# Weaving the output projection of one token group into the attention of the next

## What was changed

- The projection of group g - 1 is no longer a step of its own: its 64 pieces of four matmuls (one tile, four heads) are issued after the quads of group g, spread evenly (`fill_range`): two a quad in group 1, one and a third in group 2, one in group 3. They go tile by tile into one PSUM bank of their own, `w_ps`. Only the projection of group 3 stays at the end, in eight banks (`fin`).
- To make room in PSUM there are two pairs of score banks, not three: the scores of a quad wait for the exponentials of the quad before. The values get two banks (`o_ps`), read by the normalisation directly, so the copy to `osb` goes.
- x and gate have eight buffers, loaded five tiles ahead; the result is written over x and stored from there, and a load waits for the store of the tile eight places earlier.
- The gate tiles of the feed-forward part (`gout`) have eight buffers, not two.
- The loads of keys, values, relations and the first queries move from SyncE's queue to ScalarE's, where they are issued during the second half of the feed-forward part.

```diff
--- before.py
+++ after.py
@@ -35,7 +35,10 @@
 N_PIECE = P_O + 64
 NQK = 8 + 32
 NUNIT = NQK + 12
-STEPS = (("a", 0), ("a", 1), ("w", 0), ("a", 2), ("w", 1), ("a", 3), ("w", 2), ("w", 3))
+NGO = 8
+NXW = 8
+AHEAD = 5
+NQUAD = 16 * (1 + 2 + 3 + 4)
 
 
 def _ap(h, off, dims):
@@ -44,6 +47,20 @@
 
 def quads_before(g, h):
     return 16 * sum(gg + 1 for gg in range(g)) + h * (g + 1)
+
+
+def fill_range(g, q):
+
+    if g == 0:
+        return 0, 0
+    n = 16 * (g + 1)
+    return 64 * q // n, 64 * (q + 1) // n
+
+
+def fill_tile(g, q):
+
+    a, b = fill_range(g, q)
+    return 16 * (g - 1) + b // 4 - 1 if b > a and b % 4 == 0 else None
 
 
...
@@ -145,18 +162,16 @@
         vsb = at("vsb", 16, [128, NTT * 512], BF16)
         rkn = at("rkn", 32, [128, 8 * 512], BF16)
         rks = at("rks", 40, [128, 4 * 1024], BF16)
-        qg = at("qg", 48, [128, 16 * 512], BF16)
-        rqn = [at("rqn0", 176, [128, 8 * 512], BF16), at("rqn1", 88, [128, 8 * 512], BF16)]
-        rqs = [at("rqs0", 198, [128, 4 * 512], BF16), at("rqs1", 96, [128, 4 * 512], BF16)]
-        pt = at("pt", 100, [128, 3 * 2048], BF16)
-        ob = at("ob", 112, [128, 2 * NH * 512], BF16)
-        osb = at("osb", 144, [128, 2 * 512], F32)
-        ssb = at("ssb", 148, [128, 2 * 512], F32)
-        rcp = at("rcp", 152, [128, 2 * 512], F32)
-        xw = at("xw", 156, [128, 4 * 512], F32)
-        gw = at("gw", 164, [128, 4 * 512], BF16)
-        wtmp = at("wtmp", 168, [128, 2 * 512], F32)
-        yw = at("yw", 184, [128, 4 * 512], F32)
+        qg = [at("qg0", 56, [128, 8 * 512], BF16), at("qg1", 88, [128, 8 * 512], BF16)]
+        rqn = [at("rqn0", 48, [128, 8 * 512], BF16), at("rqn1", 96, [128, 8 * 512], BF16)]
+        rqs = [at("rqs0", 180, [128, 4 * 512], BF16), at("rqs1", 104, [128, 4 * 512], BF16)]
+        pt = at("pt", 108, [128, 3 * 2048], BF16)
+        ob = at("ob", 120, [128, 2 * NH * 512], BF16)
+        ssb = at("ssb", 152, [128, 2 * 512], F32)
+        rcp = at("rcp", 156, [128, 2 * 512], F32)
+        wtmp = at("wtmp", 160, [128, 2 * 512], F32)
+        xw = at("xw", 164, [128, NXW * 512], F32)
+        gw = at("gw", 184, [128, NXW * 512], BF16)
 
         with ExitStack() as PA:
             tp = PA.enter_context(nc.psum_tensor("tp", [128, 2 * E], BF16))
@@ -170,9 +185,12 @@
         with ExitStack() as PD:
             dps = PD.enter_context(nc.psum_tensor("d_ps", [128, 4096], F32))
         with ExitStack() as PE_:
-            sc = PE_.enter_context(nc.psum_tensor("sc", [128, 6 * 512], F32))
-            ops = PE_.enter_context(nc.psum_tensor("o_ps", [128, 512], F32))
+            sc = PE_.enter_context(nc.psum_tensor("sc", [128, 4 * 512], F32))
+            ops = PE_.enter_context(nc.psum_tensor("o_ps", [128, 2 * 512], F32))
             sms = PE_.enter_context(nc.psum_tensor("sm_ps", [128, 512], F32))
+            wps = PE_.enter_context(nc.psum_tensor("w_ps", [128, 512], F32))
+        with ExitStack() as PF:
+            fin = PF.enter_context(nc.psum_tensor("fin", [128, 4096], F32))
 
         cst = sem("cst"); iL = sem("iL"); csL = sem("csL")
...
@@ -235,11 +253,13 @@
                     else:
                         eng.wait_ge(dT, 8 * (p + 1))
             else:
-                e, hq = (i - P_O) // 4, (i - P_O) % 4
-                if hq < 3:
-                    eng.wait_ge(oW, 3 * e + hq + 1)
+                ge, hq = (i - P_O) // 4, (i - P_O) % 4
+                if hq == 3:
+                    eng.wait_ge(oT, 4 * (ge + 1))
+                elif ge < 12:
+                    eng.wait_ge(oW, 3 * (4 * ge + 3) + hq + 1)
                 else:
-                    eng.wait_ge(oT, 4 * (e + 1))
+                    eng.wait_ge(oW, 12 * ge + 4 * hq + 4)
...
+                        in_=gout[:, (n % NGO) * 512:(n % NGO + 1) * 512],
+                    ).then_inc(gS[n % NGO], 16)
+
+                for n in range(64):
                     store_g(n)
...
                 def load_w(i):
                     e, t = i // 4 % 4, i // 16 * 4 + i % 4
-                    if i >= 4:
-                        sync.wait_ge(oY, i - 3)
+                    s = i % NXW
+                    if i >= NXW:
+                        sync.wait_ge(yS[s], 16 * (i // NXW))
                     sync.dma_start(
-                        out=xw[:, (i % 4) * 512:(i % 4 + 1) * 512],
+                        out=xw[:, s * 512:(s + 1) * 512],
                         in_=_ap(x_h, t * 128 * E + e * 512, [[E, 128], [1, 512]]),
-                    ).then_inc(wL[i % 4], 16)
+                    ).then_inc(wL[s], 16)
                     sync.dma_start(
-                        out=gw[:, (i % 4) * 512:(i % 4 + 1) * 512],
+                        out=gw[:, s * 512:(s + 1) * 512],
                         in_=_ap(spg_h, t * 128 * E + e * 512, [[E, 128], [1, 512]]),
-                    ).then_inc(wL[i % 4], 16)
+                    ).then_inc(wL[s], 16)
 
                 def store_y(i):
                     e, t = i // 4 % 4, i // 16 * 4 + i % 4
+                    s = i % NXW
                     sync.wait_ge(oY, i + 1)
                     sync.dma_start(
                         out=_ap(y_h, t * 128 * E + e * 512, [[E, 128], [1, 512]]),
-                        in_=yw[:, (i % 4) * 512:(i % 4 + 1) * 512],
-                    ).then_inc(yS[i % 4], 16)
...
+                        in_=xw[:, s * 512:(s + 1) * 512],
+                    ).then_inc(yS[s], 16)
+                    if i + AHEAD < 64:
+                        load_w(i + AHEAD)
+
+                for i in range(NGO):
+                    sync.wait_ge(gS[i], 16 * (64 // NGO))
+                for i in range(AHEAD):
+                    load_w(i)
+                for g in range(NG):
+                    for q in range(16 * (g + 1)):
+                        if q == 0 and g >= 1:
+                            sync.wait_ge(eQ, quads_before(g, 0))
+                            load_q(sync, g, 1)
+                            if g + 1 < NG:
+                                load_rq(sync, g + 1)
+                        if q == 8 * (g + 1) and g + 1 < NG:
+                            sync.wait_ge(eQ, quads_before(g, 8))
+                            load_q(sync, g + 1, 0)
+                        i = fill_tile(g, q)
+                        if i is not None:
...
+                def scores(g, h, i, k):
+                    kv = kv_of(h)
+                    cols = [128 * c if i == g else 0 for c in range(4)]
+                    outs = []
+                    for c in range(4):
+                        o0 = c * 512 + (cols[c] if c % 2 == 0 else 0)
+                        outs.append(sc[:, o0:o0 + 512 - cols[c]])
+                    for a in range(2):
+                        if k == 0:
+                            tensor.wait_ge(dV, 56 + 2 * a + 2)
+                        else:
+                            tensor.wait_ge(eEx, 2 * (k - 1) + a + 1)
+                    if h < 4:
...
+                            kc = (h - 4) * 512 + i * 128
+                            tensor.matmul(
+                                outs[c], rkn[32 * c:32 * c + 32, kc:kc + 128],
+                                rqn[g % 2][32 * c:32 * c + 32,
+                                           (h - 4) * 512 + cols[c]:(h - 3) * 512],
+                                start=True, stop=False)
+                    for c in range(4):
+                        j = 4 * i + c
+                        mm = tensor.matmul(
+                            outs[c],
+                            kfm[:, kv * S + j * 128:kv * S + (j + 1) * 128],
+                            qg[h // 8][:, h % 8 * 512 + cols[c]:(h % 8 + 1) * 512],
+                            start=(h >= NGH), stop=True)
+                        if c % 2 == 1:
+                            mm.then_inc(eC, 1)
 
...
                         if i == 0 and which == 0:
+                            if x < 2:
+                                tensor.wait_ge(dV, 56 + 4 + x + 1)
+                            else:
+                                tensor.wait_ge(eNo, x - 1)
+                        if i == 0 and which == 1:
                             if x == 0:
-                                tensor.wait_ge(dV, 64)
+                                tensor.wait_ge(dV, 63)
                             else:
-                                tensor.wait_ge(eOc, x)
-                        if i == 0 and which == 1 and x >= 1:
-                            tensor.wait_ge(eSc, x)
+                                tensor.wait_ge(eSc, x)
                         for c in range(4):
                             if which == 0 and c % 2 == 0:
                                 if i == g:
...
                             mm = tensor.matmul(
-                                (ops, sms)[which][:, n0:512],
+                                ops[:, (x % 2) * 512 + n0:(x % 2 + 1) * 512]
+                                if which == 0 else sms[:, n0:512],
                                 vsb[:, j * 512 + kv * 128:j * 512 + (kv + 1) * 128]
```

(265 more changed lines are left out.)

110 lines of the change are left out of this document (removed).

## The computation

```python
x = x                                   # (8, 2048, 2048), one [S, E] slab per core
xn = layernorm(x)
q, k, v = heads of xn @ Wq.T, Wk.T, Wv.T      # 16 query heads, 4 key/value heads, D = 128
q, k = rope(rms_norm(q)), rope(rms_norm(k))
bias = einsum('bhsr,bhtr->bhst', Rq, Rk)      # 12 heads of rank 32; the first 4 are made symmetric
scores = q @ k.T / sqrt(D) + bias * graph_scale   # heads 12 to 15 have no bias
attn = softmax(where(causal, scores, min))
s = (attn @ v) @ Wo.T
h = silu(xn @ gate_w.T * gate_s) * (xn @ up_w.T * up_s)       # INTER = 5632
g = silu(h @ down_w.T * down_s)
return x + s * g
```

## Baseline

| | |
|---|---|
| median of 3 runs | 3376.39 us (3371.41 to 3378.35) |
| the profiled execution, its own time | 3404.89 us |
| its span on the slowest core (core 2) | 3403.2 us, mean granted clock 0.947 |
| spans of the eight cores | 3341.5 to 3403.2 us |
| TensorE busy | 3067.5 us (90%) |
| projection matmuls (L710), all four groups | 243.2 us busy, mean 401 ns, x1024; 109.6 us idle before them |
| stretch 2640 to 2800 us | TensorE 105.13 of 160 us, granted clock 0.86, DMA share 0.63 |
| stretch 3200 to 3403 us | TensorE 144.03 of 203 us, granted clock 0.86, DMA share 0.78 |
| stretch 2580 to 2640 us | TensorE 50.36, ScalarE 44.72 of 60 us, granted clock 1.00, DMA share 0.25 |
| share of the chain over the last 923 us | 29.2% gate loads (`gw<-sp_g`) |

### Its profile

The page is one execution under the profiler, slowest core; times in us unless marked ns, Lnnn a source line. Parts: engine busy times, 40 slices in busy tenths (PEclk is TensorE's granted clock), DMA queues, the critical chain, the costliest instruction groups (busy, mean ns, idle before and its releaser), DMA issues.

```text
span 3403.2 us, 36592 instructions; the slowest of 8 cores (3341.5 to 3403.2 us)
## 1 busy us (share of the span) xinstructions
PE 3067.5 (90%) x14312; PEld 1362.8 (40%) x14312; DVE 747.1 (22%) x938; ACT 735.5 (22%) x844; POOL 189.2 (6%) x362
## 2 busy tenths in 40 slices
PE   3699999999999999999999999999977668779966
PEld 2344444444444444444444444444433223323422
DVE  3446666201000000000001000000024222222222
ACT  2334443100000000000000000000037317327700
POOL 0000000000000000000000000000000000000000
PEclk8688899999999999999999999999999889989988
DMA  5332223344444444455444444674441470460098
GB/s 145 128 89 57 53 61 71 75 76 75 78 77 75 78 77 82 85 87 88 79 76 75 74 81 75 124 154 85 83 82 49 94 160 13 98 151 1 6 191 198
DMA packets 132383, 298.32 MB, mean 88 GB/s; under 512 B 22904, under 2 KB 63864, under 8 KB 129656
## 3 DMA queue, kind: packets, MB, share of 16 engines
q0 software_dynamic: 51552, 187.72, 33.1%
q1 hardware_dynamic: 80664, 108.26, 11.0%
HBM read 441.68 MB, written 41.94 MB: 142 GB/s over the span
## 4 chain that ended last, share of the span: by engine, by line
PE 72%; DMA 12%; ACT 5%; DVE 4%; SPq 4%; issue 3%; DVEq 1%; ACTq 0%
PE f_ps L559 36%; PE d_ps L582 14%; PE u_ps L525 10%; DMA gw<-sp_g 8%; PE sc L682 2%; PE sm_ps L637 2%; PE o_ps L637 2%; DMA sp_g<-gout 2%; DMA xt<-x 2%; ACT pt L842 2%; PE vps L462 1%; DVE ssb L1006 1%; PE sc L710 1%; ACT rcp L816 1%; SPq L380 1%
## 5 line engine op out<-in xcount | busy, mean ns | idle before, releaser
L559 PE MATMUL f_ps<-xn,ring 128*128 128x512 bf16 x5632 | 1218.8, 380 | 1.7 <-DVE st_r L899 1.7
L559 PEld LDWEIGHTS f_ps<-xn,ring 128*128 128x128 bf16 x5632 | 551.6, 98 | 668.7 <-issue 6.0
L582 PE MATMUL d_ps<-ring,hfm 128*128 128x512 bf16 x2816 | 619.7, 384 | 16.9 <-DVE dtmp L994 16.9
L582 PEld LDWEIGHTS d_ps<-ring,hfm 128*128 128x128 bf16 x2816 | 277.6, 99 | 358.7 <-issue 33.9
L525 PE MATMUL u_ps<-xn,ring 128*128 128x512 bf16 x1664 | 414.7, 404 | 0.0
L842 ACT ACTIVATE pt<-sc,st_bneg 128x1024 bf16<-128x1024 f32 (+1 forms) x320 | 296.0, 978 | 269.9 <-PE sc L682 268.7
L985 DVE SCALAR_TENSOR_TENSOR hfm<-f_ps,c_ups,sg 128x1024 bf16<-128x1024 f32 x88 | 113.0, 1284 | 1091.5 <-PE f_ps L559 1084.3
L710 PE MATMUL sc<-ring,ob 128*128 128x512 bf16 x1024 | 243.2, 401 | 109.6 <-DVE wtmp L1048 109.6
L799 ACT ACTIVATE sg<-f_ps,c_gates 128x1024 f32<-128x1024 f32 x88 | 98.0, 1113 | 1083.5 <-PE f_ps L559 1083.5
L525 PEld LDWEIGHTS u_ps<-xn,ring 128*128 128x128 bf16 x1664 | 170.7, 103 | 222.1 <-issue 110.5
L710 PEld LDWEIGHTS sc<-ring,ob 128*128 128x128 bf16 x1024 | 103.4, 102 | 247.6 <-issue 141.1
(11 more groups left out here) (76 smaller groups left out, 1330.7 us busy)
## 6 DMA issues: line engine op xcount, KB each, us to landing
ring<-wg POOLq DMA_DIRECT2D x88, 512.0 KB, 5.1
ring<-wu POOLq DMA_DIRECT2D x88, 512.0 KB, 5.2
ring<-wd POOLq DMA_DIRECT2D x88, 512.0 KB, 5.2
ring<-wo POOLq DMA_DIRECT2D x64, 512.0 KB, 11.9
xt<-x SPq DMA_DIRECT2D x16, 1024.0 KB, 5.9
xw<-x SPq DMA_DIRECT2D x64, 256.0 KB, 8.4
y<-yw SPq DMA_DIRECT2D x64, 256.0 KB, 7.5
ring<-wq POOLq DMA_DIRECT2D x16, 512.0 KB, 5.5
```

The source lines that it names most:

```text
L559: mm = tensor.matmul(fps[:, po + q * 512:po + (q + 1) * 512], ring_ap(fb + 2 * ic + which, ec * 128, 128), xn[:, ec * S + half * 1024 + q ...
L582: mm = tensor.matmul(dps[:, t * 512:(t + 1) * 512], hfm[:, ic * 1024 + t * 128:ic * 1024 + (t + 1) * 128], ring_ap(pc, i * 512, 512), star ...
```

## Measured

Change in run time: -7.1%.

| | before | after |
|---|---|---|
| median | 3374.6 us | 3135.97 us |
| ratio, 95% interval | | 0.9289 (0.927 to 0.9307) |
| span of the profiled execution | 3403.2 us, core 2 | 3133.6 us, core 3 |
| mean granted clock, by core | 0.947 to 0.970 | 0.988 to 0.989 |
| first gate matmul (`f_ps`) to first attention matmul, median of the cores | 1854.0 us | 1825.0 us |

Of this the last stage gave 205 us and the feed-forward part 29 us, by the medians of the cores. One of the four executions after ran in a slower state (3338.6 us, the cores of one die at a granted clock of 0.91 to 0.92); the ratio compares the fast ones.

The account below looks back on a forecast made before the run. Last stage bound in turn by projection loads through VectorE and by ScalarE's exponential; 148 us saved on projections plus perhaps 35 of waits, less 5 to 10, gives about 175 to 195 us less: 3190 us, range 3145 to 3240.

Parts of the forecast that it names:

- the projections' own time: Last stage: 395 us of projections standing alone, less 169 us woven into attention, less 78 for the last: about 148 us saved.
- The full clock that the forecast hoped for: Woven part of the last stage: a full clock there would add to the sum of 175 to 195 us less.
- the waits for ScalarE that the filling takes over: Attention: of TensorE's 31.1 and 21.3 us of waits for ScalarE, perhaps 35 us go, some 12 at the start.
- The 5 to 10 us set against the gain: Last stage: 5 to 10 us lost to two score pairs, one projection bank and Wo pieces just in time in group 1.
- eight gate buffers counted only at the start of attention: Start of attention: eight gate buffers free ScalarE from the stores, ending some 12 us of waiting.
- The way to the other side: Woven quads: lockstep with ScalarE, VectorE and gate loads costs 1.4 us in each of 144, about 3390 us; slower 0.02.

## Afterwards

### Why the prediction was right in kind and too small in size

**The main cause.** The gain hangs on weaving the output projection of one token group between the score blocks of the next attention group (a block is one head's scores against 512 keys). The old projection steps were bound by their gate, x and weight loads (DMA engines 87 to 90% busy, TensorE idle for 32 to 42% of the time), and the attention between them left the DMA engines at 3% and TensorE waiting a little in each block for ScalarE. Put together, each fills the other's holes: TensorE's waits for projection tiles and weights fell from 136.2 to 15.1 us, and those inside the attention from 75.7 to 17.5. With all the rest of the change kept and only the matmuls gathered into one burst after each attention group, the kernel took 3358 us, 222 us more than the 3136 of the change and 0.5% less than before.

How much of this only weaving can give is not shown. The burst kept the single projection bank and the tile-by-tile order that suit the weaving, and waited 47.3 us for that bank and 59.5 us for weights. Without these waits it would be at about 3251 us, an estimate. So the weaving's own share lies between about 115 and 222 of the 239 us. A kernel with the deep buffers, several projection banks and no weaving was not run.

**Right: the projections' own time.** The forecast took 395 us for the projection steps that stood alone, less 169 us of matmuls moved into the attention, less 75 to 80 us for the last projection, which still stands alone: 148 us saved. The last projection took 77 us in the profiled execution, and the 211 us that its last stage lost, less the 58 us of the next point, leave 153; that is a difference, not a measurement of its own. The full clock that the forecast hoped for in the woven part came (0.99 to 1.00), but it was in these 148 us already, since the moved matmuls were priced at full clock.

**Too small: the waits for ScalarE that the filling takes over.** The forecast put this at 35 us, some 12 of it the wait at the start of attention, and read only the waits in front of the score matmuls with the position bias. All waits inside the attention for the exponential, the mask and the copy were 75.7 us before and 17.5 after: 58 us gone. Some 10 of these are the wait at the start, which the eight gate buffers ended (with two put back alone the first group took 63.2 us instead of 53.2), and 6.5 the waits for mask and copy, which stay away without the filling too. That leaves some 42 us for the filling, where the forecast had 23. That the filling took them over was shown by leaving out three of four woven matmuls: 125 us of work less, but only 78 us of time, with 38.6 us more of waits for the exponential. The 5 to 10 us set against the gain were about right in kind: two weight pieces came late for 3.2 us, and the projection bank cost no wait.

**The step that failed: eight gate buffers counted only at the start of attention.** The forecast gave them the 12 us of the first wait there and nothing in the feed-forward part. But the wait shows in the profile before: ScalarE waited 92.6 us for the stores of its two gate tiles, VectorE 66.8 us for ScalarE, and TensorE 16.9 us for VectorE between the column blocks of the down projection, where also some matmuls then ran at a lower clock (granted clock 0.96 to 0.98 in five of eight stretches of 77 to 83 us; 619.7 us busy against 608.1). The feed-forward part went from 1854.0 to 1825.0 us. With two gate buffers put back alone, the kernel took 3168 us and this part 1850.0: 25 of the 29 us are theirs, and the other 4 stay open. These 29 us were missed outright, and without them 3136 would be 3165, inside the range. Another 20 were missed in the last stage: 205 us by the medians of the cores where the sum had 175 to 195, chiefly the mis-sized waits of the point above.

**The way to the other side did not come.** The fear was that two score pairs and one projection bank tie TensorE to ScalarE and VectorE, 1.4 us a block. The woven blocks have enough matmuls between one use of a score pair and the next: TensorE was busy for 550 of 554.6 us. Without the filling the lockstep is real: in the burst form the attention waited 85.9 us for ScalarE (69.2 before the change, start included) and the bank cost 1 us a tile.

**What the other parts gave.** With four x and gate buffers loaded two tiles ahead, the woven kernel took 3150 us: the deeper x and gate buffers are worth 14 us there, in the last projection alone; what they would give projections that all stand alone was not measured. The moved loads were not undone by themselves; that what they give is small is only inferred, since two gate buffers alone bring back nearly all of the feed-forward time.

The Trainium skill says, in "Perfetto Trace Analysis", section Optimization Strategy, that a kernel whose most contended engine changes from stretch to stretch may gain by interleaving the stretches. The trace agrees: the last stage took 684.6 us with the two woven (core 3) and 895.9 us with them in turn (core 2).

### What to carry to other kernels

Where one stage waits for loads and its neighbour leaves the DMA engines idle, look for independent work to weave, and price it by both sides: the waits for loads that end, and the small waits of the other stage that the moved work fills. Add up all lines of waits of that stage, not the one or two largest. And follow a change of buffers to every place that uses them: a wait of 92.6 us on an engine that seems off the path reached TensorE as 17 us of idling and 12 us more of busy time, part of it at a lower clock. When you test whether the weaving itself brings the gain, give the unwoven form the banks and the order that suit it; the burst here kept those of the woven form, and 106.8 us of its waits are theirs.

### What the runs showed of the hardware

- TensorE's clock followed the waits. In the projection steps before, with waits of up to 20.0 us, the granted clock was 0.80 to 0.85 on average, so part of the matmuls ran at the lower level, 1.2 GHz; in the woven stretch it was 0.99 to 1.00, nearly all at 2.4 GHz. TensorE's busy time for the same matmuls was 29 us less. The Trainium skill describes this in "TensorE: Matmul & The Clock Gate", section HAM oscillation: waits for DMA between bursts let the engine fall to the lower clock, again and again. The trace agrees.
- The same transfers landed sooner when spread: x tiles in 5.3 us instead of 8.4 and stores of y in 3.7 instead of 7.5 (medians). The query loads of the last stage, which now fall amid that traffic, landed later: in 13.1 us instead of 7.1.
- Handing one PSUM bank over from TensorE to VectorE and back cost TensorE 47.3 us in 45 waits in the burst form, about 1 us a tile, and nothing when a score block's matmuls stood between.
- In the profiled execution before, cores 2 and 3 ran from 160 to 420 us at a granted clock of about 0.83, with TensorE busy for 258 of 260 us, while the other cores had 1.00 in the same stretch; the feed-forward parts of these two began at 652.5 and 645.2 us, those of the others at 617.6 to 625.4. No run here explains it.
